# Second layer of a two-layer graph network: a third tile of 32 a round is copied out of the node table on VectorE and ScalarE instead of being gathered

### Which function is being tuned?

```python
# N = 12500 nodes, D = 96, E = 200000 edges sorted by dst
def _L0_gnn_ref(x, edge_index, edge_attr, We, be, W1, b1, W2, b2, gamma, beta):
    src, dst = edge_index
    msg = relu(x[src] + edge_attr @ We + be)            # edge_attr (E, 32)
    aggr = segment_sum(msg, dst, num_segments=N)
    h = relu((x + aggr) @ W1 + b1) @ W2 + b2
    ...                                                 # batch norm
    return relu(h)

def _L1_gnn_ref(x, edge_index, edge_attr, W1, b1, W2, b2, Ws, bs, Wn, bn):
    src, dst = edge_index
    h = relu(edge_attr @ W1.T + b1)                     # edge_attr (E, 17)
    w = h @ W2.T + b2
    msg = w * x[src]
    agg = segment_sum(msg, dst, num_segments=N)
    return relu(x @ Ws.T + bs + agg @ Wn.T + bn)

x = layernorm(x + _L0_gnn_ref(x, ...32...))
x = layernorm(x + _L1_gnn_ref(x, ...17...))
```

### What was edited?

In the second layer a third tile of every round from round 1 on (tile 7 of block 3) is no longer gathered: its 128 columns are copied from `xT` into the third part of `xgT`, turned by TensorE in a slot of its own, one block after the next round's two other tiles, and put into a new tile `gz` by ScalarE; VectorE multiplies it in `join` by itself. Before, VectorE copied 96 columns a round and ScalarE 96; now each copies 160, in up to two register loads a block. A one-hot for edges beyond the window is now built in one instruction and not eight. The window's width is written as one for each layer, 80 in both.

```diff
     COL_U = 1
     COL_FROM = (5, 1)
-    COL_SLOT = (1, 3)
+    PAIR_SLOT, THIRD_SLOT = 3, 1
     COL_LEAD = (-COL_FROM[0], ROUNDS - COL_FROM[0] - COL_FROM[1])
     THIRD_U = 3
-    SHORT = ((COL_U, ROW_U, THIRD_U), (COL_U, ROW_U))
+    SHORT = (COL_U, ROW_U, THIRD_U)
 
 
     DVE_FIRST = {0: ((2, 0, 20), (2, 20, 20)), 1: ((0, 0, 24), (0, 24, 20)),
                  2: ((0, 44, 24), (0, 68, 20)), 3: ((0, 88, 20), (0, 108, 20))}
     ACT_FIRST = {3: ((1, 76, 20), (1, 96, 12)), 0: ((1, 108, 20), (2, 40, 16)),
                  1: ((2, 56, 20), (2, 76, 16)), 2: ((2, 92, 20), (2, 112, 16))}
-    DVE_COLS = 24
-    ACT_COLS = 8
-    MIXED_COLS = 16
+    DVE_SECOND = {0: ((0, 0, 24), (0, 24, 20)), 1: ((0, 44, 24), (0, 68, 20)),
+                  2: ((0, 88, 20), (0, 108, 20)), 3: ((2, 0, 16), (2, 16, 16))}
+    ACT_SECOND = {0: ((1, 64, 20), (2, 112, 16)), 1: ((1, 84, 24), (1, 108, 20)),
+                  2: ((2, 32, 20), (2, 52, 20)), 3: ((2, 72, 20), (2, 92, 20))}
...
-    assert RING * (DVE_COLS + ACT_COLS) == P and SP_ROWS[1] + RING * MIXED_COLS == P
-    assert sum(n for step in (DVE_FIRST, ACT_FIRST) for parts in step.values() for _, _, n in parts) == 3 * P - SP_ROWS[0]
+    for rows, plans in ((SP_ROWS[0], (DVE_FIRST, ACT_FIRST)), (SP_ROWS[1], (DVE_SECOND, ACT_SECOND))):
+        assert sum(n for plan in plans for parts in plan.values() for _, _, n in parts) == 3 * P - rows
...
+        gz = sb("gz", [P, D])
...
-        def columns_free(r):
-
-            return r * RING + (BLOCKS + COL_SLOT[1] + 1)
+        def cols_landed(layer, r):
+
+            return r + (layer * (ROUNDS - COL_FROM[0]) + 1 - COL_FROM[layer])
+
+        def pair_turned(r):
+
+            return r * RING + (BLOCKS + RING + PAIR_SLOT + 1)
+
+        def third_turned(r):
+
+            return (r + 1) * RING + (BLOCKS + RING + THIRD_SLOT + 1)
...
-                        for j in range(TILES - (columns and u in SHORT[layer])):
+                        for j in range(TILES - (columns and u in SHORT)):
...
-            def turn_edges(u, s, uses, F, columns=None):
-
-
-                pe.wait_ge(ea_in[u], uses * 16 + 16)
+            def turn_edges(u, s, uses, F, tiles=(), edges=True):
+
+
+                if edges:
+                    pe.wait_ge(ea_in[u], uses * 16 + 16)
                 pe.wait_ge(eaT_ready, s + RING)
                 rows = HALF * F
-                if columns is not None:
-                    pe.wait_ge(xg_dve, columns * RING + RING)
-                    pe.wait_ge(xg_act, columns * RING + RING)
-                    for n in range(2):
-                        nc.tensor.transpose(ps_xg[n], xgT[:, n, :], ident[0:D, 0:D])
-                for h in range(2):
-                    last = nc.tensor.transpose(ps_eaT[0:rows, h * P:(h + 1) * P],
-                                               ea[:, u, h * rows:(h + 1) * rows], ident[:, :])
+                for place, n, landed in tiles:
+                    for semaphore, value in landed:
+                        pe.wait_ge(semaphore, value)
+                    last = nc.tensor.transpose(ps_xg[place], xgT[:, n, :], ident[0:D, 0:D])
+                if edges:
+                    for h in range(2):
+                        last = nc.tensor.transpose(ps_eaT[0:rows, h * P:(h + 1) * P],
+                                                   ea[:, u, h * rows:(h + 1) * rows], ident[:, :])
                 last.then_inc(eaT_made, 1)
...
+                        tiles = ()
+                        if v % RING == PAIR_SLOT:
+                            r = t + v // RING
+                            if exists and not (isinstance(r, int) and r < COL_FROM[layer]):
+                                tiles = ((0, 0, ((first_cols_in, cols_landed(layer, r)),)), (1, 1, ((mixed_cols_in, cols_landed(layer, r)),)))
+                        if v % RING == THIRD_SLOT and v >= RING:
+                            r = t + (v // RING - 1)
+                            if not (isinstance(r, int) and r < COL_FROM[layer]):
+                                tiles = ((0, 2, ((third_cols_dve, cols_landed(layer, r)), (third_cols_act, cols_landed(layer, r)))),)
+                        if exists or tiles:
+                            turn_edges(v % RING, s if exists else BLOCKS - 1 + (v % RING) + layer * BLOCKS, t + (v // RING + layer * ROUNDS), F1, tiles, exists)
...
+            def take_third(s, r):
+
+                act.wait_ge(eaT_made, s + (RING + 1))
+                act.wait_ge(gz_free, r + (1 - COL_FROM[1]))
+                act.sem_inc(act_waited, 1)
+                nc.scalar.copy(gz[:, :], ps_xg[0]).then_inc(gz_in, 1)
...
                 def take_columns(t, u):
-                    if not (isinstance(t, int) and not COL_FROM[1] <= t + 1 < ROUNDS):
-                        if u == 0:
-                            act.wait_ge(eaT_made, columns_free(t + 1))
+                    for tile, first, count in ACT_SECOND[u]:
+                        r = t + (1 if u else tile == 1)
+                        if isinstance(r, int) and not COL_FROM[1] <= r < ROUNDS:
+                            continue
+                        if tile == 1 and u == 0:
+                            act.wait_ge(eaT_made, pair_turned(r - 1 if isinstance(r, int) else t))
                             act.sem_inc(act_waited, 1)
-                        single_columns.issue(0, t + 1, RING * DVE_COLS + u * ACT_COLS, ACT_COLS)
-                        single_columns.issue(1, t + 1, SP_ROWS[1] + u * MIXED_COLS, MIXED_COLS).then_inc(xg_act, 1)
+                        if tile == 2 and u == 2 and first == 32:
+                            act.wait_ge(eaT_made, third_turned(r - 1 if isinstance(r, int) else t))
+                            act.sem_inc(act_waited, 1)
+                        last = single_columns.issue(tile, r, first, count)
+                        if tile == 1 and first + count == P:
+                            last.then_inc(mixed_cols_in, 1)
+                        if tile == 2 and first + count == P:
+                            last.then_inc(third_cols_act, 1)
...
-                def build_far_onehot():
-                    for j in range(TILES):
-                        last = nc.vector.tensor_scalar(onehot_far[:, j, :], iota_row[:, :], rel_far[:, j:j + 1], None, ALU.is_equal)
-                    return last
+                wide = WINDOW[layer]
+
+                def build_onehot(to, rel):
+                    return nc.vector.tensor_tensor(to[:, :, 0:wide], ps_iota[:, 0:wide].unsqueeze(1).to_broadcast([P, TILES, wide]),
+                                                   rel.unsqueeze(2).to_broadcast([P, TILES, wide]), ALU.is_equal)
...
+                        if short and u == THIRD_U:
+                            dve.wait_ge(gz_in, t + (1 - COL_FROM[1]))
+                            nc.vector.tensor_tensor(half[:, most:], ps_feat[h][:, most:HALF * D], gz[:, :], ALU.mult).then_inc(gz_free, 1)
...
-                        dve.wait_ge(eaT_made, columns_free(t + 1))
+                        dve.wait_ge(eaT_made, pair_turned(t))
                         dve.sem_inc(dve_waited, 1)
-                    columns.issue(0, t + 1, u * DVE_COLS, DVE_COLS).then_inc(xg_dve, 1)
+                    if u == RING - 1:
+                        dve.wait_ge(eaT_made, third_turned(t))
+                        dve.sem_inc(dve_waited, 1)
+                    for tile, first, count in DVE_SECOND[u]:
+                        last = columns.issue(tile, t + 1, first, count)
+                    if u == 2:
+                        last.then_inc(first_cols_in, 1)
+                    if u == RING - 1:
+                        last.then_inc(third_cols_dve, 1)
```

More of the change, by code:

```diff
@@ L67, in gnn_two_layers_kernel @@
     assert ROUNDS * RING == BLOCKS
-    WINDOW = 80
+    WINDOW = (80, 80)
+    WIDEST = max(WINDOW)
     META = 12
@@ L139, in gnn_two_layers_kernel @@
         ones = sb("ones", [P, P])
-        iota_row = sb("iota_row", [P, WINDOW])
+        iota_row = sb("iota_row", [P, WIDEST])
         We_diag = sb("We_diag", [P, HALF * D])
@@ L182, in gnn_two_layers_kernel @@
         rel_all = sb("rel_all", [P, BLOCKS * TILES])
-        aggA = sb("aggA", [D, N + WINDOW])
-        spare = sb("spare", [P, N + WINDOW])
+        aggA = sb("aggA", [D, N + WIDEST])
+        spare = sb("spare", [P, N + WIDEST])
         xT = spare[0:D, :]
@@ L201, in gnn_two_layers_kernel @@
         rel_far = sb("rel_far", [P, TILES])
-        onehot = sb("onehot", [P, 2, TILES, WINDOW])
+        onehot = sb("onehot", [P, 2, TILES, WIDEST])
         gx = sb("gx", [P, D])
@@ L208, in gnn_two_layers_kernel @@
         gy = sb("gy", [P, D])
+        gz = sb("gz", [P, D])
         row_src = sb("row_src", [P, 2, P], i32)
         col_src = sb("col_src", [P, 2, P], i32)
-        onehot_far = sb("onehot_far", [P, TILES, WINDOW])
+        onehot_far = sb("onehot_far", [P, TILES, WIDEST])
         ck_rows = sb("ck_rows", [PN, KN * D])
@@ L235, in gnn_two_layers_kernel @@
         ps_ck = bank[1]
```

(84 more changed lines are left out.)

6 lines of the change are left out of this document (3 added, 3 removed).

### Where does the old version spend its time?

How to read it: one execution, slowest core, us unless ns; L and a number is a source line. 1 busy time by engine, 2 the same in 40 slices (tenths; PEclk the granted TensorE clock), 3 DMA queues, 4 the chain that set the end, 5 groups by cost and what they waited for, 6 DMA issues and landing times.

```text
span 3736.2 us, 96524 instructions
## 1 busy us (share of the span) xinstructions
PE 2958.1 (79%) x16426; PEld 2451.2 (66%) x16427; DVE 1754.5 (47%) x14437; ACT 1779.9 (48%) x12222; POOL 2790.8 (75%) x3024
## 2 busy tenths in 40 slices
PE   6777666666676666666779899999888899899997
PEld 4444444444444444444579888888888888899996
DVE  3145555555555554555534444444444444444453
ACT  3145555555555555555554444444444444444442
POOL 7777777777777777777577777777777777777776
PEclk9888899889989998999665666666776656665566
DMA  5222222222222222222322222222222222222221
GB/s 128 55 53 57 55 56 55 57 56 55 57 55 57 56 55 56 56 56 54 105 59 51 52 53 54 52 51 52 56 52 52 51 56 52 51 52 55 52 56 42
DMA packets 193014, 213.33 MB, mean 57 GB/s; under 512 B 82956, under 2 KB 145828, under 8 KB 192748
## 3 DMA queue, kind: packets, MB, share of 16 engines
q0 software_dynamic: 93056, 143.12, 19.3%
q1 hardware_dynamic: 99692, 67.85, 6.5%
HBM read 201.03 MB, written 9.60 MB: 56 GB/s over the span
## 4 chain that ended last, share of the span: by engine, by line
POOL 51%; issue 21%; PE 16%; DVE 4%; DMA 2%; DVEq 2%; ACT 2%; POOLq 1%; ACTq 0%; SPq 0%
POOL g L696 51%; PE bank L835 4%; PE bank L824 4%; PE bank L846 4%; DVE xgT L468 2%; DMA g<-in_x_dram,idx 1%; ACT xgT L468 1%; DVEq L464 1%; PE bank L798 1%; DMA g<-x_rows,idx 1%; PE bank L790 1%; PE bank L780 1%; POOL shared_f L709 0%; PE bank L879 0%; PE bank L880 0%
## 5 line engine op out<-in xcount | busy, mean ns | idle before, releaser
L696 POOL DMA_INDIRECT g<-x_rows,idx x1472 | 1389.2, 944 | 451.7 <-issue 434.1
L696 POOL DMA_INDIRECT g<-in_x_dram,idx x1436 | 1356.6, 945 | 438.7 <-issue 432.0
L468 DVE COPY xgT<-spare 96x4 uint8 x12000 | 947.7, 193 | 760.9 <-issue 760.9
L468 ACT COPY xgT<-spare 96x4 uint8 x10768 | 1092.3, 189 | 347.3 <-issue 339.6
L846 PE MATMUL bank<-onehot,g 128*96 128x80 f32 x6272 | 807.0, 300 | 5.6 <-DVE aggA L1398 5.6
L846 PEld LDWEIGHTS bank<-onehot,g 128*96 128x96 f32 x6272 | 789.6, 217 | 6.5 <-issue 6.1
L835 PE MATMUL bank<-V_s,hT 97*128 97x96 f32 x3136 | 602.5, 368 | 143.0 <-DVE g L1416 142.2
L835 PEld LDWEIGHTS bank<-V_s,hT 97*128 97x128 f32 x3136 | 577.0, 280 | 184.3 <-issue 96.8
L798 PE MATMUL bank<-g,ident 128*128 128x384 f32 (+1 forms) x784 | 372.4, 560 | 375.2 <-DMA g<-in_x_dram,idx 372.0
L1164 ACT ACTIVATE hT<-bank,cols 96x512 f32<-96x512 f32 x392 | 266.7, 682 | 740.0 <-PE bank L824 739.6
L824 PE MATMUL bank<-eaT,V_pad 68*96 68x128 f32 x3136 | 557.4, 353 | 8.2 <-ACT eaT L1060 8.2
(11 more groups left out here) (113 smaller groups left out, 1291.2 us busy)
## 6 DMA issues: line engine op xcount, KB each, us to landing
gx<-in_x_dram SPq DMA_DIRECT2D x3344, 0.4 KB
gx<-x_rows SPq DMA_DIRECT2D x3072, 0.4 KB
ea<-in_edge_attr_dram SPq DMA_DIRECT2D x196, 128.0 KB
g<-x_rows,idx POOLq DMA_INDIRECT x1472
g<-in_x_dram,idx POOLq DMA_INDIRECT x1436
ea<-in_edge_attr_dram SPq DMA_DIRECT2D x196, 68.0 KB
shared<-in_x_dram SPq DMA_DIRECT2D x25, 187.5 KB
shared<-in_x_dram SPq DMA_DIRECT2D x12, 384.0 KB, 4.3
```

Of the source, the lines that this page charges most:

```text
L468: last = self.copy(xgT_bytes[:, to:to + 4], xT_bytes[:, ds(col, 4)])
L696: nc.gpsimd.indirect_dma_start(out=g[:, u, j * D:(j + 1) * D], out_offset=None, in_=table[:, :], in_offset=bass.IndirectOffsetOnAxis(ap=id ...
```

### How long did it take before?

| | us |
|---|---|
| median of three runs (lowest, highest) | 3737.56 (3737.18, 3739.22) |
| profiled execution, its own time | 3738.05 |
| its span in the trace | 3736.2 |
| PE busy | 2958.1 (79%) |
| DVE busy | 1754.5 (47%) |
| ACT busy | 1779.9 (48%) |
| POOL busy | 2790.8 (75%) |
| mean granted TensorE clock | 0.773 |
| chain that ended last | POOL 51%, issue 21%, PE 16%, DVE 4% |

### What happened to the run time?

New time over old: 0.9933, so faster.

| | before | changed |
|---|---|---|
| median, us | 3738.76 | 3727.36 |
| lowest to highest of 20 runs, us | 3737.18 to 3740.05 | 3686.72 to 3781.64 |
| ratio to before, 95% interval | | 0.9933 (0.9912 to 0.9954) |
| profiled execution: own time, span | 3738.05, 3736.2 | 3702.1, 3700.1 |
| gathers in the second layer | 1472 | 1424 |

The ratio is about 25 us gained, where 48 gathers of 1.25 us were taken away, 60 us. It leaves out the 7 of the changed kernel's 20 runs that lie over 1.5% above its fastest, though its times spread without a gap that would part them in two; the medians of all runs say 11 us, and that is the fairer figure; where kernels spread like this, go by the medians. What is new is the spread: the kernel before repeats within 3 us, the changed one spans 95 us. Over its runs time goes against the mean granted TensorE clock: 0.779 in the fastest, 0.748 in the slowest.

The account below looks back on a forecast made before the run. GpSimd's gathers were taken to set the second layer's pace: 3737.6 - 60 = 3677.6 us, with 8 us allowed for rounds in which VectorE or TensorE is last, so 52 us gained: 3686 us, between 3676 and 3722 in 8 of 10 cases.

Parts of the forecast that it names:

- the 52 us forecast: Whole program: 60 us from the removed gathers less 8 us allowed for rounds where VectorE or TensorE is last.
- 48 gathers of 1.25 us are worth 60 us if nothing else catches it: GpSimd, second layer: one gather fewer in rounds 1 to 48 removes 60 us, giving 3677.6 us.
- TensorE at some 37 us a round at 1.2 GHz: TensorE, second layer: about 205 instructions a round at 27 per 5 us; loses almost a microsecond, regained at 2.4 GHz.
- VectorE at 36.0 of 36.2 us: VectorE, second layer: 37.5 less 9.0 us waiting for rows plus 7.5 us new work, against GpSimd's round of 36.2 us.
- The added part: VectorE's new work a round: four further calls less the shortened first calls 7.3 us, extra multiply 0.2 us.
- Ring buffers take up most of this; I allow 8 us: Second layer: buffers absorb most TensorE and VectorE delays; 8 us allowed for rounds where one is last.
- ScalarE has more room: ScalarE, second layer: named as having more room than VectorE beside GpSimd's round; no size given.
- The way in which it could end slower: VectorE's longer blocks and TensorE's slow stretches alternate: 37.8 us a round, 16 us lost, 3753 us; slower by over 0.2%: 0.07.

### Why was the prediction partly right and its time wrong?

It forecast 3686 us, between 3676 and 3722, and faster with a chance of 0.88. The kernel became faster (by about 25 us by the ratio of 0.9933, by 11 us by the medians), but by less than half of the 52 us forecast, and its median of 3727.36 us lies above the range.

The main cause of the measured outcome: with 29 gathers a round, GpSimd (36.2 us) no longer sets the second layer's pace throughout. TensorE and VectorE do, in turn. TensorE needs 39.4 us a round at a granted clock of 0.50 (44 us with a chunk of nodes), and it spent about 70% of 1900 to 3650 us there (a mean of 0.65 is 0.70 x 0.5 + 0.30 x 1). At 2.4 GHz it could do a block in 5.6 us, but VectorE, with 64 more columns a round, needs 32 to 33.5 us a round and holds it. The ring of four buffers fills, and GpSimd waits, up to 4.8 us at a time. In the profiled execution (3702.1 us) it stood 15 us in this way, and the end came another 7.5 us later after the last gather; with ScalarE's columns back to 96, in an execution of 3759.5 us, it stood 83 us. It takes both engines: with VectorE's columns back to 96 the kernel took 3678.4 us, with half of the V2 products left out of TensorE 3679.4 us, each the full 60 us. With ScalarE's columns back to 96 it took 3728.9 us, as changed. Whether it is the length of VectorE's round that counts or how its work lies in the round is open (see the end of this section).

TensorE's clock did not change with the edit: before it, too, the mean was 0.65 in the second layer and a round at 0.50 took 39.4 to 45 us, over the 37.5 us of 30 gathers. There VectorE left TensorE room to win it back, GpSimd never waited over 0.3 us, and in 19 runs the program's time stayed within 3 us while its clock went from 0.763 to 0.777.

- "48 gathers of 1.25 us are worth 60 us if nothing else catches it": right. 3737.6 - 60 is 3677.6, and the three runs that took work from VectorE or TensorE came to 3678.4, 3679.4 and 3679.7 us.
- TensorE at some 37 us a round at 1.2 GHz, so "almost a microsecond" lost: this is the step that failed, a mis-sized term. 205 recorded instructions at 27 per 5 us are 38.0 us and not 37. And a short window also counts the instructions that its edges cut: over the unbroken 133 us of the changed kernel it is 656, or 24.7 per 5 us, which makes 41.6 us with the chunks' share in it. From the start of one block's products to the next's it is 9.9 us, 39.4 us a round, and the chunks add some 4 us every second round. It loses 3 to 8 us a round there, not under one. The same start-to-start distance stood in the trace before.
- VectorE at 36.0 of 36.2 us: too high, 32 to 33.5 us where it waits for nothing. The added part was sized well (copies and register loads are 22.8 us a round after and 15.2 before, 7.6 more, where 7.3 was said); the rest still held waits for TensorE. The two errors point opposite ways.
- "Ring buffers take up most of this; I allow 8 us": failed together with the TensorE term. A buffer carries a delay only if it is won back. Before, the pair won it back; after, VectorE was 3 to 22 us behind the gathers in every round in which columns are copied. Against the 60 us the kernel gave back 35 (by the ratio) to 49 us (by the medians).
- "ScalarE has more room": right.
- The way in which it could end slower, the two waiting for each other in turn at 37.8 us a round, 3753 us, is the mechanism that happened, in part: 5 of 20 runs are above 3745 us. It was priced as a rival with a small chance (0.07 for slower) and not as the likely case.

Within the changed kernel the gain goes with TensorE's clock, from run to run (0.748 to 0.779 over the program, 3781.6 to 3686.7 us); which of the two drives the other is not shown. The Trainium skill, TensorE: Matmul & The Clock Gate, Part 1, says that the default state is throttled and that "activity releases the throttle". This case agrees in part: all 43 rises of the granted clock between 1900 and 3650 us came while TensorE worked without a pause, all 43 falls at or just after a pause. But it was also busy 132.76 of 133 us at a granted 0.50, so being busy was not enough here. The measurement decides.

Left open: where on VectorE the columns are saved matters, and why was not settled. 32 columns taken from the first three blocks of a round gave 3682.7 us, with all of them given to ScalarE, and 3679.7 us, with 32 left out; the clock over the program was 0.796 to 0.808. Taken from the last block they gave a median of 3731.6 us at 0.758 to 0.780, though VectorE's quick rounds are 31 to 33 us in all three. The blocks within the round differ: three of 6 to 7.6 us and one of 11 to 12.7 us in the first two, four of 7 to 9.8 us in the third. TensorE's waits for VectorE differ too: 7.0 and 7.7 us at the longest against 4.8 us (the last in an execution of 3750.7 us). The same 160 columns with a long third block gave 3715.0 us, but there the waits came to 5.1 us at the longest, so whether long waits help remains untested.

### What carries over to other kernels?

When the engine that sets the pace is made faster, price the next two together: a pair that hands work back and forth can be too slow even if relieving either one alone is enough, as it was here (3678.4 and 3679.4 us). Ask what one engine needs while the other is at its slowest, and how fast it can win that back. Take the duration of an engine's round from start to start of the same product at each clock level, not from its busy share or a count of records. A kernel whose runs begin to spread by 2.5%, where it repeated within 0.1%, has left a steady pace for one that depends on TensorE's clock; here 32 columns a round moved from VectorE's first three blocks to the engine with room, ScalarE, brought both the time (3682.7 us) and the steadiness back. The same number moved from its last block did not (3731.6 us), so such a move has to be tried in more than one place.

### What was not expected of the hardware?

- TensorE stayed at 1.2 GHz through 133 us of unbroken float32 work, and its mean clock from 1900 to 3650 us went from 0.61 to 0.71 between profiled executions of kernels whose TensorE work was the same (ScalarE's columns back to 96, 3759.5 us; VectorE's cut to 32 a block, 3680.2 us).
- The branch back to the head of VectorE's loop of a round took 0.30 us in most of these kernels and 2.8 to 2.9 us (medians, from the branch's start to the next record of VectorE's sequencer) in the three in which VectorE copied 128 columns. The Trainium skill, Runtime: NRT & Kernel Launch, Instruction fetch mechanics, says that a taken branch to instructions outside the window held by the engine costs a fetch; the step from 0.30 to 2.85 us would agree with that, but no run here shows the fetch itself.
- Work added on two engines, 64 columns each, was nearly free while GpSimd's round was 37.5 us (ratio 1.0011) and cost over half of the gain at 36.2 us.
